# Own places for copied tiles, fixed pairs numbered first, and the weighing split between VectorE and GpSimd

### What is the reference?

```python
# first layer: gate, four experts of hidden width 512, one shared expert
full_agg = context_c.mean(axis=1)                     # and the means without wrist, without head
gate_scores = softmax((gate_in @ gate_w + gate_b) * (1.0 + scale) + shift)
topk_w, topk_i = top_k(gate_scores, 2)                # normalised to a sum of one
mask = ones((E, L)); mask[1, wrist] = 0; mask[2, head] = 0
for e in range(E):
    h = gelu_tanh(context_c @ ew1[e] + eb1[e])
    out = out + w_be[:, e][:, None, None] * mask[e][None, :, None] * (h @ ew2[e] + eb2[e])
x = x + out + gelu_tanh(context_c @ sw1 + sb1) @ sw2 + sb2
# second layer: w = gelu(layernorm(cond) @ W1) @ W2, cut to a1, b1, a2, b2 per batch
mid = gelu(x @ base_down + (x @ a2) @ b2.T)
x = x + x + mid @ base_up.T + a1-b1 product of mid
```

### What does the change do?

Six places for copied weights take the place of three; four of them lie over `w`, `W2` and other tensors, and the copy of the last two waits until the product with `W2` is done. VectorE numbers the batches of the four fixed tiles ahead of the others and writes them to `own_numbers`; GpSimd starts its gathers with those and loads the other numbers later. Two weight splits come behind the first two gathers. GpSimd widens the weights of the slots to one factor for each token (`wtoken`); VectorE multiplies a whole tile with it into one of three `part_sum` buffers, and GpSimd adds each half to its batch. Two small products on TensorE move ahead, `taken` is read from PSUM, and VectorE takes over the rounding of seven routed chunks (it had five).

```diff
-    NZ, NH, NX, NW = 4, 5, 6, 3
+    NZ, NH, NX, NP = 4, 5, 6, 3
+    ROUTED_OWN = PAIR * OWN
...
+        with nc.sbuf_tensor("w", [128, NE, 2, H], F32) as w, nc.sbuf_tensor("W2", [128, R, QD], F32) as W2:
+            pass
+        spare = sb("spare", [128, 4, 2, 2, H], F32R)
+        mid = sb("mid", [128, B, T])
...
-        spare_hi = sb("spare_hi", [128, NW, 2, H], F32R)
-        spare_lo = sb("spare_lo", [128, NW, 2, H], F32R)
+        spare_end = sb("spare_end", [128, 2, 2, 2, H], F32R)
+        spare_w = [v[:, n] for v, n in ((spare, 0), (spare, 1), (spare_end, 0), (spare_end, 1), (spare, 2), (spare, 3))]
...
-        DVE_ROUNDS = (11, 15, 19, 23, CHUNKS - 1)
+        DVE_ROUNDS = (10, 13, 16, 19, 22, 25, CHUNKS - 1)
...
             def copy_spare(n):
-                e = expert[PAIR * n]
-                if n >= NW:
-                    sp.wait_ge(y_ok, last(HALVES + OWN + n - NW) + 1)
-                for to, src in ((spare_hi, w_hi), (spare_lo, w_lo)):
...
-            for n in range(NW):
+                if n >= 4:
+                    sp.wait_ge(adapt_ok, 1)
+                for k, src in enumerate((w_hi, w_lo)):
...
+            for n in range(2):
                 copy_spare(n)
             sp.wait_ge(left_zero, 1)
             sp.wait_ge(lr_hi_ok, 1)
...
-            for n in range(NW, SPARE):
+            for n in range(2, SPARE):
                 copy_spare(n)
...
-            for k in range(4, 2 * NE):
+            for k in range(4, 2 * NE - 2):
                 weight_lo(k)
 
-            pool.wait_ge(numbers_ok, 1)
+            pool.wait_ge(own_numbers_ok, 1)
...
+            def token_weights():
+
+                pool.wait_ge(wslot_copied, 1)
+                for g, (_, p0, n) in enumerate(REGIONS):
+                    pool.tensor_copy(wtoken[:, :, p0:p0 + n],
+                                     wslot[:, g, :].unsqueeze(2).broadcast_to([128, SLOTS, n])).then_inc(wtoken_ok, 1)
+
+            def add_tile(t):
+
+                pool.wait_ge(y_read, read_count(HALVES + t))
+                for j in range(PAIR):
+                    if t == 0 and j == 0:
+                        pool.wait_ge(xb_ok, 3 * HALVES)
+                    else:
+                        pool.wait_ge(acc_ok, HALVES + PAIR * t + j)
+                    place = acc_flat[:, bass.ds(batch[PAIR * t + j], T)]
+                    pool.tensor_tensor(place, place, part_sum[:, t % NP, j * T:(j + 1) * T],
+                                       ALU.add).then_inc(acc_ok, 1)
+
             gather(0)
             gather(1)
+            for k in range(2 * NE - 2, 2 * NE):
+                weight_lo(k)
+            gather(2)
             pool.wait_ge(br_step, 5)
             pool.wait_ge(acc_ok, HALVES)
             for hf in range(HALVES):
                 add_bias(hf)
-            gather(2)
             gather(3)
+            token_weights()
+            pool.wait_ge(numbers_ok, 1)
+            _, more = nc.values_load_multi_w_load_instructions(
+                numbers[1:2, ROUTED_OWN:SLOTS], engines=(pool.engine,), min_val=0, max_val=(B - 1) * T,
+                skip_runtime_bounds_check_because=NUMBERS_SOUND)
+            batch = batch + more
+            gather(4)
             pool.memset(left[:].bitcast(F32), 0.0).then_inc(left_zero, 1)
-            gather(4)
+            add_tile(0)
+            gather(5)
             pool.wait_ge(lr_hi_ok, 1)
...
-                if kind == 0:
-                    gather(5)
+                add_tile(1 + kind)
             for t in range(6, TILES):
                 gather(t)
+                add_tile(t - 3)
+            for t in range(TILES - 3, TILES):
+                add_tile(t)
...
-                        pe.wait_ge(acc_ok, acc_count(u - 2))
+                        pe.wait_ge(acc_ok if u - 2 < HALVES else y_read, read_count(u - 2))
...
-                if i == 6:
+                if i == 5:
                     logits()
...
+            spread_weights()
             y_product(DENSE - 2)
             adaptive(4)
-            spread_weights()
...
-            def spare_places():
+            def own_places():
...
+                nc.vector.tensor_copy(own_numbers[:], turned_own[0:1, 0:ROUTED_OWN]).then_inc(own_numbers_ok, 1)
...
-            def add_tile(u, batch):
+            def weigh(u):
...
                 t = u - HALVES
-                y = Y[u % 2]
                 dve.wait_ge(y_ok, last(u) + 1)
-                dve.wait_ge(wslot_copied, 1)
-                dve.wait_ge(xb_ok, 3 * HALVES)
-                for j in range(PAIR):
-                    dve.wait_ge(acc_ok, acc_count(u - 1) + j)
-                    spans = [(1,) + SPAN[t]] if t < OWN else [(g, p0, p0 + n) for g, (_, p0, n) in enumerate(REGIONS)]
-                    for g, lo, hi in spans:
-                        place = acc_flat[:, bass.ds(batch[PAIR * t + j] + lo, hi - lo)]
-                        ins = nc.vector.scalar_tensor_tensor(
-                            out=place, in0=y[:, j * T + lo:j * T + hi],
-                            scalar=wslot[:, g, PAIR * t + j:PAIR * t + j + 1], in1=place, op0=ALU.mult, op1=ALU.add)
-                    ins.then_inc(acc_ok, 1)
+                dve.wait_ge(wtoken_ok, 3)
+                if t >= NP:
+                    dve.wait_ge(acc_ok, HALVES + PAIR * (t - NP + 1))
+                nc.vector.tensor_tensor(part_sum[:, t % NP, :], Y[u % 2][:, 0:PN],
+                                        wtoken[:, PAIR * t:PAIR * t + PAIR, :].rearrange("p j t -> p (j t)"),
+                                        ALU.mult).then_inc(y_read, 1)
...
-                    7: [copy_weights, count_batches, spare_places, choose_places, number_places, lambda: accumulate(0),
-                        region_bias, slot_weights, lambda: accumulate(1), adaptive_out],
+                    7: [count_batches, own_places, copy_weights, spare_places, choose_places, number_places,
+                        region_bias, lambda: accumulate(0), lambda: accumulate(1), slot_weights, adaptive_out],
                     8: [adaptive_split], 9: [copy_slots], 10: [adaptive_left],
```

More of the change, by code:

```diff
@@ L82, in z_count, with read_count @@
         return i + 1 if i < DENSE else DENSE + 2 * (i - DENSE) + n + 1
-    def acc_count(u):
-        return u + 1 if u < HALVES else HALVES + PAIR * (u - HALVES + 1)
+    def read_count(u):
+        return u + 1 if u < HALVES else u + 1 - HALVES
     with ExitStack() as ctx:
@@ L96, in sem @@
             return ctx.enter_context(nc.semaphore(name))
+        with nc.sbuf_tensor("w", [128, NE, 2, H], F32) as w, nc.sbuf_tensor("W2", [128, R, QD], F32) as W2:
+            pass
+        spare = sb("spare", [128, 4, 2, 2, H], F32R)
+        mid = sb("mid", [128, B, T])
         xT = sb("xT", [128, B, T])
-        w = sb("w", [128, NE, 2, H])
         cols = sb("cols", [128, cols_d.shape[1]])
@@ L103, in moe_lowrank_kernel @@
         base = sb("base", [128, 2, 128])
-        W2 = sb("W2", [128, R, QD])
         b2 = sb("b2", [128, QD])
@@ L136, in moe_lowrank_kernel @@
         acc_flat = acc[:].rearrange("p b t -> p (b t)")
-        mid = sb("mid", [128, B, T])
         ones = sb("ones", [32, 128])
@@ L166, in moe_lowrank_kernel @@
         raised = sb("raised", [128, E * B])
-        found = sb("found", [32, 3, E * B])
+        found = sb("found", [32, 4, E * B])
         table = sb("table", [32, 32])
         turned = sb("turned", [32, 32])
-        numbers = sb("numbers", [2, SLOTS], I32)
+        turned_own = sb("turned_own", [32, 32])
+        own_numbers = sb("own_numbers", [1, ROUTED_OWN], I32)
+        numbers = sb("numbers", [3, SLOTS], I32)
         slot_w = sb("slot_w", [32, 3])
@@ L173, in moe_lowrank_kernel @@
         wslot = sb("wslot", [128, 3, SLOTS])
+        wtoken = sb("wtoken", [128, SLOTS, T])
+        part_sum = sb("part_sum", [128, NP, PN])
         powers = sb("powers", [128, 1 + B + E])
@@ L214, in moe_lowrank_kernel @@
         target = small(128, 368, E * B)
+        near, own_target = small(128, 400, E * B), small(128, 432, E * B)
         x_in = [sem(f"x_in{i}") for i in range(HALVES)]
@@ L282, in moe_lowrank_kernel @@
         to_go_ok = sem("to_go_ok")
+        own_step = sem("own_step")
+        own_numbers_ok = sem("own_numbers_ok")
         target_ok = sem("target_ok")
@@ L298, in moe_lowrank_kernel @@
         lo_ok = sem("lo_ok")
+        y_read = sem("y_read")
         acc_ok = sem("acc_ok")
+        wtoken_ok = sem("wtoken_ok")
         o_copied = sem("o_copied")
@@ L339, in tile_weights @@
                 return w_hi[:, e], w_lo[:, e]
-            n = (u - HALVES - OWN) % NW
-            return spare_hi[:, n], spare_lo[:, n]
+            v = spare_w[u - HALVES - OWN]
+            return v[:, 0], v[:, 1]
         PIECES = tuple((b, b + 2) for b in range(0, B, 2))
@@ L369, in _ @@
             _, expert = nc.values_load_multi_w_load_instructions(
-                numbers[1:2, PAIR * OWN:SLOTS], engines=(sp.engine,), min_val=0, max_val=E - 1,
```

(74 more changed lines are left out.)

### What did one profiled run look like?

The page is one execution under the profiler, slowest core; times in us unless marked ns, Lnnn a source line. Parts: engine busy times, 40 slices in busy tenths (PEclk is TensorE's granted clock), DMA queues, the critical chain, the costliest instruction groups (busy, mean ns, idle before and its releaser), DMA issues.

```text
span 85.1 us, 1380 instructions
## 1 busy us (share of the span) xinstructions
PE 66.3 (78%) x368; PEld 55.0 (65%) x368; DVE 54.8 (64%) x171; ACT 42.0 (49%) x84; POOL 33.8 (40%) x65
## 2 busy tenths in 40 slices
PE   5999979999994079999999990697059919692970
PEld 4568567745650079999999980596069819590960
DVE  0498686897398980999887799036800730898470
ACT  1548999990000009979789773063006516900610
POOL 6545499899960199999970000000000000000000
PEclk9999999999999975999999999858955599999999
DMA  1989999997100069992000019105700650000015
GB/s 26 266 268 300 384 441 420 416 392 259 30 0 0 0 248 406 403 404 83 0 4 0 8 44 401 48 0 210 283 4 0 260 233 0 0 0 0 8 64 183
DMA packets 5255, 13.82 MB, mean 162 GB/s; under 512 B 632, under 2 KB 1536, under 8 KB 4992
## 3 DMA queue, kind: packets, MB, share of 16 engines
q1 hardware_dynamic: 4656, 12.46, 39.2%
q0 software_dynamic: 288, 1.05, 3.3%
q10 hardware_dynamic: 304, 0.23, 0.9%
HBM read 6.79 MB, written 0.52 MB: 86 GB/s over the span
## 4 chain that ended last, share of the span: by engine, by line
PE 64%; issue 14%; DVE 10%; ACT 3%; POOL 2%; POOLq 2%; DVEq 1%; ACTq 0%
PE Z L630 10%; PE Z L633 9%; PE Z L643 8%; PE Y L664 7%; PE Y L667 7%; PE Y L672 7%; PE Y L577 5%; PE S L702 5%; DVE acc L1070 3%; PE Z L728 2%; PE Z L737 2%; POOLq L459 2%; DVE taken L941 2%; POOL xs L445 2%; ACT h_hi L533 1%
## 5 line engine op out<-in xcount | busy, mean ns | idle before, releaser
L539 ACT ACTIVATE Z<-Z,cols 128x256 f32<-128x256 f32 (+1 forms) x48 | 21.6, 480 | 29.3 <-PE Z L643 29.3
L1048 DVE TENSOR_TENSOR h_lo<-Z,h_hi 128x512 fp32r<-128x512 f32 x28 | 19.0, 686 | 17.1 <-ACT h_hi L533 16.9
L630 PE MATMUL Z<-xg,spare_hi 128*128 128x256 f32 x24 | 7.9, 327 | 8.4 <-issue 8.4
L533 ACT ACTIVATE h_hi<-Z 128x512 fp32r<-128x512 f32 x23 | 13.8, 599 | 0.7
L423 POOL TENSOR_TENSOR w_lo<-w,w_hi 128x512 fp32r<-128x512 f32 x9 | 11.3, 1280 | 2.1 <-DVE w_hi L787 2.1
L630 PEld LDWEIGHTS Z<-xg,spare_hi 128*128 128x128 f32 x24 | 5.3, 222 | 9.0 <-issue 9.0
L1070 DVE SCALAR_TENSOR_TENSOR acc<-Y,wslot,acc 128x42 f32 (+3 forms) x44 | 9.8, 268 | 2.0 <-issue 0.3
L472 POOL CAST xg<-xs 128x256 fp32r x20 | 7.2, 408 | 4.8 <-issue 4.8
L664 PE MATMUL Y<-h_hi,w_hi 128*128 128x256 f32 (+1 forms) x24 | 8.7, 376 | 0.0
L630 PE MATMUL Z<-xg,w_hi 128*128 128x256 f32 x16 | 5.4, 336 | 3.8 <-POOL xg L472 3.8
L664 PE MATMUL Y<-h_hi,spare_hi 128*128 128x256 f32 x24 | 7.2, 317 | 0.8 <-issue 0.8
(11 more groups left out here) (155 smaller groups left out, 140.1 us busy)
## 6 DMA issues: line engine op xcount, KB each, us to landing
spare_hi<-w_hi SPq DMA_DIRECT2D x6, 512.0 KB, 3.5
spare_lo<-w_lo SPq DMA_DIRECT2D x6, 512.0 KB, 4.1
w<-in_w SPq DMA_DIRECT2D x10, 256.0 KB, 5.7
W<-in_W SPq DMA_DIRECT2D x2, 1024.0 KB, 9.9
w_hi<-in_w POOLq DMA_DIRECT2D x2, 512.0 KB, 8.8
xT<-in_xT SPq DMA_DIRECT2D x2, 256.0 KB, 3.8
out<-xT SPq DMA_DIRECT2D x3, 128.0 KB, 1.8
b<-in_b SPq DMA_DIRECT2D x4, 64.0 KB
```

What stands on the lines that cost most here:

```text
L533: nc.scalar.activation(h_hi[:, i % NH, :], Z[i % NZ][:], ACT.Copy).then_inc(hi_act, 1)
L539: nc.scalar.activation(z, z, ACT.Gelu_apprx_tanh, bias=bias).then_inc(h_ok, 1)
L630: pe.matmul(o, hi[:, 0, ws], xh, start=True, stop=False)
L1048: nc.vector.tensor_tensor(h_lo[:, s, :], Z[i % NZ][:], h_hi[:, s, :].bitcast(F32), ALU.subtract).then_inc(lo_ok, 1)
```

### What were the times without the change?

| what | before |
|---|---|
| runs | 85.6, 87.68, 87.73 us |
| profiled execution, its own time | 86.96 us |
| its span in the trace | 85.1 us, mean granted clock 0.920 |
| TensorE busy | 66.3 us (78%) |
| VectorE busy | 54.8 us (64%) |
| ScalarE busy | 42.0 us (49%) |
| GpSimd busy | 33.8 us (40%) |
| VectorE, tile steps into acc (line 1070) | 44 of 268 ns |
| GpSimd, one weight split (line 423) | 1280 ns |
| GpSimd, one spread of 512 elements (line 500) | 1054 ns |
| GpSimd, clearing of left (line 491) | 957 ns |

### What happened to the run time?

The edit saved 11.9% of the run time.

The changed kernel took 76.07 us, the median of ten executions (75.9 to 77.91), and the kernel before took 86.87 us in ten beside them (85.6 to 89.4). Single executions of both differ in how long TensorE runs at its lower clock, and the ratio of 0.8809, with a 95% interval of 0.876 to 0.8858, is formed from the shorter ones of each kernel. The profiled execution of the changed kernel took 77.82 us, 1.75 us more than the median; where that matters, the trace of another execution of it, of 75.90 us, is told beside it.

What follows compares the result with a forecast made beforehand. TensorE's queue was taken to bound the kernel from the first routed tile on. Savings of 18 us (12.4, nearly 3.84, about 2) less 6 us of new standstill gave a 12 us gain: 87.7 to about 75.5 us, range 72 to 80.

Steps and rivals of the forecast that it cites:

- the earlier start: Before the first routed tile: fixed pairs numbered first start the first gather earlier; nearly all of TensorE's 3.84 us wait goes.
- the shorter weighing at the end: At the end: one 256-wide weighing and two GpSimd adds replace six 42-wide steps, saving about 2 us.
- GpSimd's queue: First gather to tile 6's: GpSimd's added work outlasts TensorE's 17 us and helps cause new standstill.
- The prediction's second wait: After chunk 10: VectorE waits for `left`, cleared only behind the wide copies and second load; no size of its own.
- the new standstill: Around tiles 2 to 6: waits from GpSimd's queue and the late clearing of `left`, some 6 us lost.
- the predicted 24 us: GpSimd's estimated work between the first gather and that of tile 6, where TensorE needs 17 us.
- The transfer term: Routed tiles: a place per tile lets weight copies run ahead, removing 8.4 us standstill and 4 us low clock, 12.4 us.

### Why the time came out as it did

The main cause is the early transfer of the copied experts' weights. In the kernel before, TensorE stood still three times for 3.05, 3.48 and 1.85 us, since a copy into one of three places could begin only when an earlier tile had left it, and after two of these waits it ran 8.9 us at half the clock. (Behind the third the clock was 1.00; the prediction had it low after each.) With the old wait put back into the changed kernel, and nothing else altered, the time was 88.4 us instead of 76.07. With the six places alone put into the kernel before, it was 74.75 us instead of 86.99. The differences are 12.3 and 12.2 us by the medians and 11.0 and 10.4 us by the lowest times. The prediction had this term as 8.4 us of standstill and 4 us of low clock, 12.4 us together.

The step that failed is the earlier start. The prediction expected nearly all of the 3.84 us in front of the first routed product to go, and so they did at that point: the product began at 26.14 instead of 30.36 us. But a product of TensorE behind the first three chunks needs the weights of the slots, the gate weights by place in the tiles, and VectorE's list of small steps up to these had not become shorter: they were ready at 32.04 us, where the kernel before had them at 30.37. TensorE ran three chunks' first products and then waited 3.23 us for them. A stretch at half the clock followed, 6.10 us in the profiled execution of the changed kernel, of 77.82 us, and 3.3 us (32.6 to 35.9) in another of 75.90 us; the kernel before had such a stretch of 3.2 us behind its wait of 3.84 (31.0 to 34.2). A wait was exchanged for another one a little later, on an engine that the prediction had not followed through this stretch. With GpSimd's first gather made late again the time was 76.29 us instead of 76.07 (75.91 in four later executions), so the early start is worth 0.2 to 0.4 us here, not 3.8. That run does not show the start by itself: the weight splits moved with the gather, ran beside two other steps of VectorE, which took 2.48 us instead of 0.49, and the weights of the slots came at 31.74 us all the same.

Two of VectorE's small steps also became longer, by 2 us together: a cast of 3 x 20 numbers took 1.06 us, and a step on 128 x 8 elements 1.33 us, each until one of GpSimd's weight splits ended. In the kernel before the two took 0.16 (for 2 x 20 numbers) and 0.27 us, with no split beside them. The change moved two splits behind the first gathers and so to just this place; with the first gather and the splits made later, the cast took 0.17 us. The Trainium skill, "SBUF — State Buffer", section "Who interferes with whom", says that VectorE and GpSimd share a pair of ports, and that a copy, cast or tensor_scalar of VectorE in a two-port mode waits there until the whole instruction of GpSimd is over, if that was issued first. The trace agrees in its times: the steps end at 27.39 and 28.64 us, the splits at about 27.35 and 28.62 us; in which mode the steps ran, no run shows. Without these 2 us the weights of the slots would have been ready at about 30.1 us and TensorE's wait about 1.3 us long; that is an estimate from the rows, and no run kept the splits out of VectorE's way.

The 2 us expected from the shorter weighing at the end were not seen there. From the end of VectorE's last split of a hidden chunk to the second layer the kernel before took 2.88 us (75.71 to 78.59) and the changed one 2.92 us (66.61 to 69.53). VectorE's weighing is shorter, 416 ns for a tile instead of some 1.33 us, but two adds of 459 ns on GpSimd with about 0.16 us between them come behind it, and those of tile 8 must be over first.

GpSimd's queue did bring a standstill, as predicted: 2.08 us at tile 6, and in the trace of 77.82 us 3.50 us at a clock of 0.51 behind it. In the execution of 75.90 us it was 2.06 us, with the clock at 1.00 behind it. With the gather of that tile moved ahead of the spreads and adds the time fell to 74.71 us. The prediction's second wait, VectorE's for the cleared buffer, was there too with 3.04 us. TensorE was behind at half the clock by then and lost only 0.3 us by it in the trace of 77.82 us; in that of 75.90 it lost 1.34 us. So the new standstill that the prediction put at 6 us was 3.4 us there (1.34 and 2.06). The two waits also hang together: GpSimd stood 2.82 us for the first weighed tile, which VectorE had only behind its own wait, and this delay lies in front of the gather of tile 6. From its first gather to that one GpSimd took 26 us, 5.3 of them waiting for VectorE (1.76, 0.72 and 2.82 us); the predicted 24 us were work alone. No run cleared the buffer earlier, so what that would give stays open.

So the sum of 75.5 us was near for a reason that is partly luck. The transfer term was right in mechanism and, with 10.4 to 12.3 us measured, near in size. The earlier start and the shorter end, 5.8 us together, came to almost nothing, and the 6 us of new standstill set against them were too many in turn. Beside the kernel with the six places alone, all else that was changed costs 1.3 us. The order of GpSimd's queue can account for as much, since the one gather moved ahead gave 1.4 us back, but how the 1.3 us divides between the parts stays open. With the weighing and the adds given back to VectorE, the time was 77.11 us, but there VectorE's load of 20 numbers into registers held TensorE's queue up to 36.66 us, so that run tells nothing of the adds by themselves.

### What carries over to other kernels?

A wait whose releaser the profile cannot name, at a point where a buffer of few places is filled again, is worth more than its length: here 8.4 us of waiting carried 4.4 us of half clock with it, and a place for each tile was worth 10.4 to 12.3 us. When an early step is moved ahead, follow each engine that the next steps need through the same stretch; the first wait vanished here, and another of 3.23 us stood behind it. When work of one engine is moved in time, look at what the other engines do beside it: two weight splits of GpSimd stood beside short steps of VectorE in both places where they were put, and the steps took 2 us longer. Work moved to an engine with idle time is free only where nothing that others wait for comes behind it in that queue.

### What did the runs show of the hardware?

GpSimd is slow for plain arithmetic: a subtraction over 128 x 512 took it 1286 ns, and VectorE 686 ns with one operand in PSUM. The Trainium skill, "GPSIMD Engine Reference", in its introduction, puts VectorE at roughly twice the speed for elementwise work; 1286 to 686 is 1.9, so the trace agrees.

The load of 20 numbers into VectorE's registers lasted 4.38 us in the run with VectorE's adds and left VectorE without a step for 3.6 us of it (32.30 to 35.92 us). In the kernel before, the load of 20 numbers by GpSimd took 1.51 us. That such a load is so much longer on VectorE had not been expected. In the kernel before VectorE's load lasted 3.80 us, to 34.0 us, and its next step began at 34.11; TensorE was at the first products of chunks 8 to 10 until then and did not wait for it.

VectorE's comparison of the gate weights with zero took 1.33 us in the kernel before, when it read a copy in SBUF beside a weight split on GpSimd, and 0.19 us in the changed kernel, where it reads the same values from PSUM.
